# New instruction orders for all five engines in a single-core fp32 gated block-linear and LoRA kernel

### What does this kernel compute?

```python
def reference(x, mask, weight, bias, W_org, lora_down, lora_up, lora_keys, Wq):   # names shortened
    xn = layernorm(x)                                     # x: 2 x 1024 x 1024, over the last axis, eps 1e-5
    # s: linear layer whose weight is kept or zeroed in blocks of 32 x 32
    bm = mask.reshape(32, 32, 32, 32).sum(axis=(1, 3)) > 0
    w = (weight.reshape(32, 32, 32, 32) * bm[:, None, :, None]).reshape(1024, 1024)
    s = einsum('bsk,nk->bsn', xn, w) + bias
    # g: linear layer plus 8 low-rank experts, weighted per sequence
    base = einsum('bsi,oi->bso', xn, W_org)
    q = einsum('bi,ki->bk', xn.mean(axis=1), Wq)
    coeffs = softmax(einsum('bk,ek->be', q, lora_keys) / sqrt(128))
    h = einsum('bsi,eir->bser', xn, lora_down)
    delta = einsum('be,bser,ero->bso', coeffs, h, lora_up)
    return x + s * silu(base + delta)
```

### Which lines change?

Only the five lists change, and with them the engine of some operations; the instructions, their operands and their semaphores are made by the same code. TensorE's products keep their order; the transposes, the mask products (`CP`) and the small products between them move. GpSimd's list grows from 40 names to 77: it takes over normalisations of row halves, pieces of the masked weight, three of the four first weight sums (`T0.*`) and many of the later sums (`T2.*`, `S`), and gives one piece of work back now and then. The diff, cut to the start of each list, the last group of VectorE's and the whole of GpSimd's:

```diff
 ORDER = (
     """
-    LX0 LX2 LM0 LX1 LX3 LW0.0 LW0.1 LM1 LX4 LW1.1 LW1.0 LM2 LM3 LI LW2.0 LK LY LX5 RS2 LW3.0 ST2 RS0 LX6 LX8 RS1 RS4
...
+    LX0 LX1 LM0 LW0.0 LX2 LW0.1 LM1 LX3 LW1.1 LW1.0 LX4 LM2 LM3 LK LY LW2.0 LI LX5 LW3.0 RS0 RS3 RS2 LX6 LT6 LT7
...
     """
-    TX0.0 TX0.1 CP0 P0 TX1.0 TX1.1 CP1 TX2.0 TX2.1 P1 P2 CP2 TX3.0 P3 TX3.1 K P4 CP3 TX4.0 P5 TX4.1 P6 P7 P8 P9 P10
...
+    TX0.0 TX0.1 CP0 P0 TX1.0 TX1.1 TX2.0 CP1 P1 TX2.1 TX3.0 P2 TX3.1 P3 P4 CP2 P5 CP3 K P6 P7 TX4.0 TX4.1 P8 P9
...
     """
-    TC0.0 CA0.0 TC0.1 H4 H6 HB0.0.2 CA1.1 CA1.0 TC1.0 H2 H0 TC1.1 HB0.0.0 HB0.0.3 HB0.1.0 CA2.1 CA2.0 TC2.0 TC2.1
...
+    CA0.0 TC0.0 HB0.0.0 CA1.0 CA1.1 TC1.0 H0 TC0.1 TC2.0 HB0.0.1 TC1.1 HB0.0.2 H1 H2 H4 H6 H5 TC2.1 H7 CA2.1 H3
...
     """
-    SN0 SN2 LN0.0 CA0.1 SN1 CB0 CM0 SN3 W0.1 W0.2 W0.3 LN1.1 LN2.0 LN2.1 V4 CB1 CM1 SN4 V2 V0 R1 W1.1 LN3.0 LN3.1
...
-    QM92 V90 V87 QM93 V88 QR92 QR93 S14.3 QM94 V93 QC95 S14.4 V91 QC98 QR94 S15.3 QM95 S15.2 QR95 QM100 QR100 QC101
...
+    SN0 SN1 LN0.0 LN1.1 LN0.1 CA0.1 CB0 CM0 W0.2 W0.1 SN2 CB1 SN3 V0 CM1 LN2.1 W1.0 VB0.0.1 V2 LN3.1 VB0.0.0 V1
...
+    QR88 QR92 S14.2 V87 V91 QC95 QR93 QR94 S15.1 QC98 V89 S14.3 QM95 QR95 QC101 V96 QM100 V94 QM98 V93 V97 QR100
...
     """
-    SR0 LN0.1 SR2 SR1 W0.0 LN1.0 W1.0 SR4 SR3 W3.0 XR6 SR5 LN5.1 XR8 XR7 XR9 S3.1 XR11 XR10 S3.4 XR12 DT0.2 XR13
-    XR14 S5.4 XR15 S7.2 EG0.1.3 T1.0.1 T1.0.4 EG0.3.3 T1.2.1 S9.2 S11.3 EG1.1.3 T2.0.1 T2.1.2 T2.2.3 S15.1 QR102
+    SR0 SR1 W0.0 LN1.0 W0.3 SR2 LN2.0 SR3 LN3.0 W1.1 SR4 LN4.1 W2.0 SR5 LN4.0 LN5.1 W3.0 LN5.0 XR6 T0.0.3 T0.0.1
+    XR7 T0.0.4 XR8 XR9 XR10 S3.2 S3.4 XR11 S3.3 XR13 XR12 S4.3 DT0.3 S4.1 DT0.2 DT0.4 XR14 XR15 S4.2 S5.4 S7.2
+    EG0.1.3 T1.0.1 T1.0.4 EG0.3.3 T1.2.1 S9.1 S9.2 S10.1 S11.1 UT1.2.1 UT1.2.0 UT1.4.0 EG1.0.0 EG1.1.3 T2.0.3
+    EG1.3.0 EG1.2.0 T2.0.4 T2.1.3 T2.1.2 T2.1.4 EG1.3.3 S12.3 T2.2.3 T2.3.1 T2.3.3 T2.2.4 T2.3.2 S13.1 S13.2
+    S14.4 S15.2 S15.3 S15.4 QR102
     """,
 )
```

More of the change, by code:

```diff
@@ L125 @@
-    ST111 ST112 ST113 TS0 TS1
-    """,
-    """
-    TX0.0 TX0.1 CP0 P0 TX1.0 TX1.1 CP1 TX2.0 TX2.1 P1 P2 CP2 TX3.0 P3 TX3.1 K P4 CP3 TX4.0 P5 TX4.1 P6 P7 P8 P9 P10
-    P11 TX5.0 TX5.1 P12 BP6 P13 P14 P15 P16 BP7 BP8 P17 P18 BP9 P19 P20 P21 P22 P23 BP10 BP11 P24 P25 P26 P27 BP12
-    BP13 P28 P29 P30 P31 BP14 P32 P33 P34 P35 P36 P37 BP15 G0 P38 P39 P40 P41 P42 P43 P44 P45 P46 P47 P48 P49 P50
-    P51 P52 P53 P54 P55 P56 G1 P57 P58 E0.0.1 E0.1.1 E0.0.2 E0.1.2 E0.0.6 E0.1.6 E0.0.5 E0.1.5 E0.0.7 E0.1.7 E0.0.4
@@ L132 @@
[L132 to L136, removed]
@@ L176 @@
-    VB1.6.2 VB1.6.3 QC64 S9.1 QC60 S9.4 QM60 V58 QC65 V56 V59 QM64 V57 S10.1 V60 QR64 QR60 QM66 V62 S10.2 QR66 V61
-    S10.3 S10.4 QM65 QC67 QR65 QM67 QR67 V63 QC70 V64 S11.1 V67 V68 S11.2 QC73 V65 QM70 QM72 QR70 V70 QM73 S11.4
-    QR72 QC74 QM74 V66 V69 QR73 QC77 QR74 QM77 QR77 V71 V75 V74 S12.3 S12.1 QM79 S12.2 QR79 QC80 V76 S12.4 V72 QM80
-    V73 QR80 UT1.1.0 UT1.1.1 VU1.1.0 VU1.1.1 UT1.3.0 QC83 UT1.3.1 QM83 UT1.2.1 QC84 QR83 UT1.2.0 VU1.5.1 QM84
-    UT1.4.0 UT1.4.1 QR84 QM85 VU1.2.0 QC86 VU1.2.1 VU1.6.1 QR85 VU1.6.0 QM86 VU1.5.0 VU1.7.1 VU1.4.0 QR86 EG1.0.0
@@ L181 @@
-    VU1.7.0 EG1.1.0 EA1.0.0 EG1.0.1 VU1.4.1 VB2.0.0 VU1.3.0 EG1.1.1 EG1.0.3 VU1.3.1 EA1.0.3 EA1.1.0 EA1.0.2 EA1.1.3
-    VB2.2.0 VB2.1.0 EA1.0.1 VB2.2.1 EA1.1.2 EA1.1.1 T2.1.1 T2.0.3 EG1.2.0 VB2.1.1 T2.1.3 VB2.0.1 EG1.3.0 EA1.2.0
-    EA1.3.0 T2.0.2 T2.1.4 T2.0.4 EG1.2.1 VB2.4.1 VB2.3.0 VB2.0.3 EG1.3.1 VB2.4.0 VB2.3.1 EG1.2.3 VB2.0.2 EA1.2.3
-    EG1.3.3 EA1.2.2 EA1.3.3 V78 VB2.2.2 EA1.2.1 VB2.1.2 EA1.3.1 EA1.3.2 T2.2.1 VB2.2.3 T2.3.1 VB2.1.3 V77 T2.3.3
-    T2.2.2 VB2.3.2 VB2.3.3 T2.3.2 T2.2.4 T2.3.4 VB2.4.2 VB2.4.3 V79 V80 VB2.5.0 VB2.5.1 VB2.5.2 VB2.5.3 V81 VB2.6.3
@@ L186 @@
-    VB2.6.0 QC88 V82 S13.1 V83 VB2.6.1 VB2.6.2 S13.2 V85 QC92 V84 QM88 QR88 S14.1 S13.3 S13.4 V86 S14.2 V92 V89 QC93
-    QM92 V90 V87 QM93 V88 QR92 QR93 S14.3 QM94 V93 QC95 S14.4 V91 QC98 QR94 S15.3 QM95 S15.2 QR95 QM100 QR100 QC101
-    V97 QM101 V94 QR101 V99 QC102 QM98 V96 V98 QR98 V95 QM102 S15.4 QC105 QM105 V100 QR105 QC108 QM107 V102 V101
-    QM108 QR108 QR107 QC111 QC112 QM111 QR111 QM112 QR112 QM113 TQ0 QR113 TM0 TQ1 TR0 TM1 TR1
-    """,
-    """
-    SR0 LN0.1 SR2 SR1 W0.0 LN1.0 W1.0 SR4 SR3 W3.0 XR6 SR5 LN5.1 XR8 XR7 XR9 S3.1 XR11 XR10 S3.4 XR12 DT0.2 XR13
@@ L193 @@
-    XR14 S5.4 XR15 S7.2 EG0.1.3 T1.0.1 T1.0.4 EG0.3.3 T1.2.1 S9.2 S11.3 EG1.1.3 T2.0.1 T2.1.2 T2.2.3 S15.1 QR102
+    LX0 LX1 LM0 LW0.0 LX2 LW0.1 LM1 LX3 LW1.1 LW1.0 LX4 LM2 LM3 LK LY LW2.0 LI LX5 LW3.0 RS0 RS3 RS2 LX6 LT6 LT7
+    ST3 RS1 LX7 LX8 ST2 RS4 ST6 LX9 ST7 RS5 LX10 ST13 LT9 LX11 RS6 LT8 ST14 LX12 ST15 LX13 ST19 RS7 LT10 ST12
+    LX14 DL0 ST22 LX15 ST23 ST18 LT11 RS9 RS8 DS0.0 DS0.1 ST28 DL1 LT12 RS10 ST25 ST30 LT13 ST31 DS1.0 DS1.1
+    RS12 DL2 RS11 LT14 ST37 ST35 ST32 DS2.0 LT15 DS2.1 ST39 RS13 ST38 DL3 LG8.1 ST44 LG8.0 ST42 ST46 ST45 ST49
@@ new lines @@
+    DS3.0 LU0.1.0 LU0.1.1 LU0.7.0 DS3.1 LU0.3.0 LD0.0.3 LU0.7.1 LU0.3.1 ST52 LE0.1.0 LU0.2.0 LD0.0.0 LU0.2.1
+    LD0.1.0 ST51 LD0.1.1 LD0.0.1 ST55 LD0.1.3 LE0.0.0 LD0.1.2 LE0.0.1 LD0.0.2 LE0.0.3 LE0.1.3 LE0.1.1 LD0.2.0
+    LD0.3.0 LE0.0.2 LD0.2.1 LE0.1.2 LD0.3.1 LE0.2.0 LE0.2.1 LE0.3.0 LD0.2.2 ST58 LD0.3.3 LD0.2.3 LE0.3.3 ST57
+    LD0.3.2 LE0.3.1 LE0.2.3 LE0.2.2 LE0.3.2 RS14 ST56 RS15 LB3 LB2 LG10.0 LG9.0 LG9.1 LB0 LR0 LR1 LR2 LG11.0 LB1
+    LG10.1 LR3 LB4 LB6 ST60 LR4 ST64 LB7 ST65 LB5 LR5 ST66 LG11.1 LB8 LG12.1 LR8 ST67 LR7 LR6 LB10 LB9 LB12 ST70
@@ new lines @@
+    ST73 LR11 LG12.0 LR9 ST72 LR10 ST74 LR12 LU1.1.0 LU1.1.1 LB11 LU1.7.0 ST77 LB13 LR13 ST79 LU1.7.1 LU1.3.0
+    LD1.0.3 LD1.0.0 ST80 LU1.3.1 LD1.1.0 LU1.2.0 LR14 LU1.2.1 LB14 LR15 LD1.1.3 LD1.0.1 LD1.1.1 LD1.1.2 LB15
+    LE1.0.0 LE1.1.0 LD1.0.2 LD1.3.0 LE1.0.1 LE1.0.3 LE1.1.1 LE1.1.3 LE1.0.2 LD1.2.0 LE1.2.0 LE1.1.2 LD1.2.1
+    LE1.3.0 LD1.3.2 LD1.3.1 LD1.2.3 LB16 LD1.2.2 LE1.3.1 ST83 LE1.2.1 LD1.3.3 LE1.2.3 LE1.3.3 LE1.3.2 LG13.0
+    LE1.2.2 LG13.1 LR17 LB19 ST85 LB18 LR19 LR18 ST86 ST84 LG14.0 LR16 LB17 LG14.1 LG15.1 LB20 ST92 ST88 LG15.0
@@ new lines @@
+    ST94 ST93 LR20 LR23 LB22 LB23 LB21 LB24 LR22 ST100 LR21 ST95 LR26 LR24 LB25 LB26 ST98 ST101 LR27 LR25 LB30
+    LB27 LB29 ST102 LB28 LR28 LB31 LR30 LR29 ST105 ST108 ST107 LR31 ST112 ST111 ST113 TS0 TS1
+    """,
+    """
+    TX0.0 TX0.1 CP0 P0 TX1.0 TX1.1 TX2.0 CP1 P1 TX2.1 TX3.0 P2 TX3.1 P3 P4 CP2 P5 CP3 K P6 P7 TX4.0 TX4.1 P8 P9
+    P10 P11 TX5.0 TX5.1 P12 BP6 P13 P14 P15 BP7 P16 P17 P18 BP8 BP9 P19 P20 BP10 P21 P22 P23 BP11 P24 P25 P26
+    P27 P28 P29 BP12 P30 BP13 P31 P32 P33 P34 P35 BP14 P36 P37 G0 P38 P39 P40 P41 P42 P43 BP15 P44 P45 P46 P47
@@ new lines @@
+    P48 P49 P50 P51 P52 P53 P54 P55 P56 P57 P58 E0.0.1 E0.1.1 E0.0.2 E0.1.2 E0.0.6 E0.1.6 G1 E0.0.5 E0.1.5
+    E0.0.7 E0.1.7 E0.0.4 E0.1.4 E0.0.3 E0.1.3 E0.2.1 E0.3.1 E0.2.2 E0.3.2 E0.2.6 E0.3.6 E0.2.5 E0.3.5 E0.2.7
+    E0.3.7 E0.2.4 E0.3.4 E0.2.3 E0.3.3 P59 P60 P61 P62 P63 P64 P65 P66 P67 P68 P69 P70 P71 P72 P73 P74 P75 P76
+    P77 P78 P79 P80 P81 P82 P83 P84 P85 P86 E1.0.1 E1.1.1 E1.0.2 E1.1.2 E1.0.6 E1.1.6 E1.0.5 E1.1.5 E1.0.7
+    E1.1.7 E1.0.4 E1.1.4 E1.0.3 E1.1.3 E1.2.1 E1.3.1 E1.2.2 E1.3.2 E1.2.6 E1.3.6 E1.2.5 E1.3.5 E1.2.7 E1.3.7
@@ new lines @@
+    E1.2.4 E1.3.4 E1.2.3 E1.3.3 P87 P88 P89 P90 P91 P92 P93 P94 P95 P96 P97 P98 P99 P100 P101 P102 P103 P104
+    P105 P106 P107 P108 P109 P110 P111 P112 P113 P114
+    """,
+    """
+    CA0.0 TC0.0 HB0.0.0 CA1.0 CA1.1 TC1.0 H0 TC0.1 TC2.0 HB0.0.1 TC1.1 HB0.0.2 H1 H2 H4 H6 H5 TC2.1 H7 CA2.1 H3
+    CA2.0 HB0.0.3 TC3.0 CA3.0 HB0.1.0 TC3.1 HB0.1.1 HB0.7.0 H8 HB0.2.0 X6 H10 TC4.0 TC4.1 H9 H11 TC5.0 BA6
+    HB0.5.0 X7 TC5.1 X8 BC6 BA7 X9 H13 BC7 H12 HB0.4.0 BA9 BA8 X10 HB0.6.0 BC8 BA10 X11 H14 PB3.0 BC9 H18 X12
@@ new lines @@
+    HB0.3.0 BA11 X13 H19 BC11 PB4.0 H15 BA13 BC10 H20 H16 BA12 QS24 X14 H17 X15 QS26 D0 QS28 H24 H21 H27 H25
+    QS29 H22 PB4.1 QO30 PB5.0 H23 H29 BA15 H26 BA14 D1 QS33 BC12 H28 BC13 QS35 H32 H30 H33 QO37 H34 H31 QS36
+    BC14 H35 PB5.1 PB6.0 H36 QS40 H39 D2 QS42 QS43 H37 BC15 PB6.1 H38 H40 QO44 H44 QS47 H42 H45 GE0 H41 QS49 D3
+    H46 QS50 H43 QS53 US0.7.0 US0.1.0 U0.1.0 US0.3.0 QO51 US0.1.1 US0.7.1 U0.1.1 QS55 US0.2.0 US0.3.1 U0.6.0
+    U0.2.0 H47 US0.2.1 U0.5.1 U0.2.1 U0.5.0 QO57 H48 U0.4.0 U0.3.1 U0.4.1 U0.6.1 U0.7.0 ES0.1.0 ES0.0.0 U0.3.0
@@ new lines @@
+    U0.7.1 HB1.0.1 ES0.0.1 H55 ES0.1.1 ES0.0.3 ES0.1.3 HB1.2.0 HB1.1.0 HB1.2.1 HB1.1.1 HB1.3.0 ES0.2.0 HB1.0.0
+    ES0.3.0 HB1.3.1 HB1.4.0 HB1.4.1 HB1.0.2 ES0.3.1 ES0.2.1 HB1.0.3 ES0.2.3 GE1 ES0.3.3 HB1.2.2 HB1.1.2 HB1.2.3
+    H49 HB1.5.1 H50 HB1.3.2 H54 HB1.5.2 HB1.1.3 HB1.3.3 QS59 H51 HB1.6.1 HB1.4.3 HB1.4.2 H53 HB1.6.2 HB1.5.0 H59
+    H52 H57 HB1.5.3 H56 H60 QS62 QS64 HB1.6.0 HB1.6.3 QS63 QF65 H61 H62 QF60 QF64 H58 QO66 QS68 QS70 QF67 H66
+    H64 H67 H65 QS71 QF70 QO72 H63 H72 H70 QF74 QF73 H68 H69 QS75 QS77 H71 QS78 H73 QF77 QO79 H74 H75 QF80
```

34 lines of the change are left out of this document (added).

### What does the profiler show before the change?

The page is one execution under the profiler, slowest core; times in us unless marked ns, Lnnn a source line. Parts: engine busy times, 40 slices in busy tenths (PEclk is TensorE's granted clock), DMA queues, the critical chain, the costliest instruction groups (busy, mean ns, idle before and its releaser), DMA issues.

```text
span 427.9 us, 6112 instructions
## 1 busy us (share of the span) xinstructions
PE 414.2 (97%) x1857; PEld 336.1 (79%) x1857; DVE 382.6 (89%) x592; ACT 240.8 (56%) x427; POOL 52.7 (12%) x61
## 2 busy tenths in 40 slices
...
GB/s 299 408 409 185 125 146 303 312 225 288 221 306 313 300 289 163 364 379 303 295 382 268 61 123 196 170 369 360 295 368 371 352 100 124 94 227 236 189 249 162
DMA packets 45280, 110.51 MB, mean 258 GB/s; under 512 B 4928, under 2 KB 6208, under 8 KB 44480
## 3 DMA queue, kind: packets, MB, share of 16 engines
...
## 4 chain that ended last, share of the span: by engine, by line
PE 36%; DMA 6%; DVE 6%; issue 4%; ACT 2%; SPq 1%; DVEq 0%; ACTq 0%
PE psA L1011 12%; PE psA L1012 12%; PE psA L1013 12%; DMA b_hi<-d_dram 2%; DMA d_snaps<-d_dram 1%; DMA b_raw<-in_up_dram 1%; DMA s_in<-s_dram 1%; DMA xres<-in_x_nat_dram 1%; DVE cst L1509 1%; DVE a_lo L1394 1%; DVE b_lo L1394 1%; DVE b_raw L1404 1%; SPq L974 0%; DVE cst L1477 0%; ACT cst L1295 0%
## 5 line engine op out<-in xcount | busy, mean ns | idle before, releaser
L1011 PE MATMUL psA<-b_hi,a_hi 128*128 128x512 f32 (+1 forms) x444 | 173.4, 391 | 0.6 <-ACT snaps L1279 0.6
L1013 PE MATMUL psA<-b_hi,a_lo 128*128 128x512 f32 (+1 forms) x444 | 172.1, 388 | 0.0
L1012 PE MATMUL psA<-b_lo,a_hi 128*128 128x512 f32 (+1 forms) x444 | 172.0, 387 | 0.0
L1011 PEld LDWEIGHTS psA<-b_hi,a_hi 128*128 128x128 f32 x444 | 83.4, 188 | 18.4 <-ACT snaps L1279 1.3
L1013 PEld LDWEIGHTS psA<-b_hi,a_lo 128*128 128x128 f32 x444 | 83.4, 188 | 17.3
L1012 PEld LDWEIGHTS psA<-b_lo,a_hi 128*128 128x128 f32 x444 | 83.4, 188 | 16.4
L1394 DVE TENSOR_TENSOR b_lo<-b_raw,b_hi 128x512 fp32r<-128x512 f32 (+2 forms) x78 | 59.6, 790 | 0.2 <-ACT b_hi L1235 0.2
L1235 ACT ACTIVATE b_hi<-b_raw 128x512 fp32r<-128x512 f32 (+2 forms) x66 | 44.7, 716 | 20.4 <-DVE b_raw L1401 5.1
L1279 ACT ACTIVATE snaps<-psA 128x512 f32<-128x512 f32 x39 | 23.1, 591 | 39.6 <-PE psA L1013 39.6
L1221 ACT ACTIVATE a_hi<-s_raw 128x512 fp32r<-128x512 f32 x52 | 31.7, 623 | 15.3 <-DVE s_raw L1385 13.6
L1394 DVE TENSOR_TENSOR a_lo<-s_raw,a_hi 128x512 fp32r<-128x512 f32 x52 | 35.1, 689 | 1.0 <-ACT a_hi L1221 0.8
...
## 6 DMA issues: line engine op xcount, KB each, us to landing
...
```

The lines of the kernel that those rows point to most:

```text
L1011: nc.tensor.matmul(ps, l_hi, r_hi, start=first, stop=False, skip_group_check=True)
L1012: nc.tensor.matmul(ps, l_hi, r_lo, start=False, stop=False, skip_group_check=True)
L1013: return nc.tensor.matmul(ps, l_lo, r_hi, start=False, stop=over, skip_group_check=True)
```

### What were the times without the change?

| | before |
| --- | --- |
| time, median of 3 runs | 430.11 us |
| span of the profiled execution | 427.9 us |
| TensorE (PE) busy | 414.2 us (97%) |
| VectorE (DVE) busy | 382.6 us (89%) |
| ScalarE (ACT) busy | 240.8 us (56%) |
| GpSimd (POOL) busy | 52.7 us (12%) |
| DMA | 110.51 MB, mean 258 GB/s |

### What did the forecast say?

TensorE was taken to bound the kernel almost everywhere, with gains only at the start: 1.8 + 1.1 + 0.5 - 0.5 = 2.9 us, so 430.1 - 2.9 = 427.2 us, range 424.0 to 430.4.

### What happened to the run time?

Slower: a run takes 9.0% more time than it did.

The kernel became slower: 468.34 us (466.26 to 469.85, six runs) against 430.30 us before (429.53 to 431.18, six runs), a ratio of 1.0898 with a 95% interval of 1.0872 to 1.0923. That is 38.0 us; the prediction said 427.2 us.

The account below looks back on a forecast made before the run.

Parts of the forecast that it names:

- VectorE is relieved, so what follows keeps up: After the start: three first weight sums, most `LN` and two `W` pieces leave VectorE for GpSimd, so the early start lasts.
- 0.5 us of new stalls: Charge against the gain: some 40 more slow GpSimd sums, late ones in series (`S15.2` to `S15.4`), cost 0.5 us.
- three such waits: Weight builds and last groups: TensorE waits for GpSimd sums, 0.8 us longer each; early start lost; 432.5 us; slower, chance 0.16.
- The middle has under 1 us per 100 us to give: Between 300 and 400 us: TensorE is busy 99.11 of 100 us with products unchanged, so little can be won there.
- the chain: Start: mask counted by 10.54 us, mask rows formed only at 12.30 us behind another tile's statistics, first product at 14.45 us.
- the 1.8 us: Start: `CB0` put right behind the mask count brings the mask rows and first product 1.8 us earlier.
- the third of the clock's price (1.1 us): First product: half clock costs 3.3 of its 6.66 us; a shorter gap gives back about a third, 1.1 us.
- the 0.5 us of an earlier second product: Start: `SN1` ahead of `SN2` readies the second transposed tile for the second product, some 0.5 us gained.

### Why was the prediction wrong?

The forecast was 427.2 us, faster by 2.9 us; the kernel took 468.34 us, slower by 38.0 us.

**The main cause.** VectorE became the engine that TensorE waits for, by two parts of the change that were measured apart. The new lists alone, with the 43 operations that had moved to GpSimd back on VectorE (and six that GpSimd had given up), cost 25.3 us; the 43 moves alone, with the old lists otherwise as they were, cost 12.9 us; together 38.2 us, against the 38.0 us of the whole.

The moves cost time because GpSimd's added operations took more from VectorE than they gave. A VectorE instruction with two inputs in SBUF stood still while GpSimd read SBUF: 83 such instructions overlapped a GpSimd operation after the change and took 44.9 us more than their form did before, while 34 overlapping ones with at most one SBUF input took nothing more. VectorE lost 37 instructions and its busy time rose from 382.6 to 400.1 us. Between the products that stand at 339 and 364 us before, VectorE does 41 instructions in either kernel, in 24.8 us before and in 38.1 us after, and the second of these products comes 13.9 us later. That GpSimd's reading does it was seen without any move: 44 throwaway sums beside the old lists cost 25.1 us, as many microseconds of memsets, which read nothing, 6.0 us; without the late statistics that both have, 15.7 and 1.5 us.

With the new lists as they are, cutting 36 of GpSimd's sums to 16 columns, with their results no earlier than before, brought the loss from 38.0 to 22.4 us (15.7 us less); letting the results come early, to 14.3 us; cutting 14 more operations, to 7.4 us. These kernels leave the work out, and VectorE is lighter in the last one than before the change (364.5 us busy). So the 30.6 us (38.0 - 7.4) are what the length of GpSimd's operations costs with these lists; they do not clear the lists, which cost 25.3 us with the same work back on VectorE.

**"VectorE is relieved, so what follows keeps up" failed.** The prediction held that the early start would last because the moved operations leave a crowded VectorE. A moved sum saves 0.69 us of VectorE, but one of the sums that collided made a VectorE instruction 1.1 us longer (1.78 us where it takes 0.69). With the same 43 operations moved and the old orders kept, VectorE was busy for 387.2 us with 549 instructions, and the kernel took 443.84 us against 430.92. Only at the start did the moves help: with the old orders the products stood 1.8 us ahead at 49 us, and lost it later.

**"0.5 us of new stalls" is the term that was mis-sized.** What it stood for, stalls by GpSimd's sums, came to 12.9 us with the moves alone, and the sum had no term at all for what the new lists could cost, 25.3 us. The prediction priced a GpSimd sum by the difference of two durations, 0.8 us, and only where TensorE would wait for it directly. It saw three such waits as the worst case and named 432.5 us. The direction of that worst case came true; its price was wrong, since a sum on GpSimd was also paid by what VectorE did meanwhile, and VectorE had 7% of idle time between 300 and 400 us.

**"The middle has under 1 us per 100 us to give" was right and beside the point.** It bounds the gain. It says nothing of the loss: between 300 and 400 us TensorE went from 99.11 to 88.76 us busy. VectorE, at 92.80 of 100 us beside it, was the place to look for that. Nor did the products keep their own time: behind such waits the granted clock was 0.50 for 20.5 us in all, where the kernel before held 1.00 from 20 to 426 us, and TensorE was busy for 14.6 us longer with the same matmuls.

**The start: the chain was read rightly, the gain was not there.** The mask rows came 1.7 us earlier (10.63 us, 12.30 before) and so did the first product (12.73 us, 14.45 before), as forecast. Then its second chunk stood behind the masking of the third, which waited for the load of the second half of its weight quadrant (13.79 us), and a GpSimd operation beside the two drew them out to 2.15 us; the product went on at 15.99 us, still at clock 0.50, and the transposes behind it came at 21.27 us, 20.95 before. The step that failed is to follow only the first of a product's four chunks. So neither the 1.8 us, nor the third of the clock's price (1.1 us), nor the 0.5 us of an earlier second product came: the second product started at 22.99 us, 22.88 before.

**The orders by themselves.** With the 43 operations put back on VectorE, the new orders took 456.18 us, and 449.14 us with most of GpSimd's remaining work cut as well. The trace of the first of these shows where: between the products that stand at 339 and 364 us before, VectorE does 49 instructions in 31.4 us with the new list and 41 in 24.8 us with the old one, and the second product comes 9.3 us later. So the new list has more of VectorE's work ahead of the same products there. Whether that is the whole of the loss, and which of the five lists costs it, was not separated and stays open. Nor is it settled whether the last 7.4 us of the kernel with 50 short operations are order or the 8.8 us of standing still that its trace still has.
